# Softplus by ScalarE's own function ahead of a selective scan, and loops of the scan written out

## The edit

Three things change. Softplus is one ScalarE activation out of PSUM into `xd`, with the bias inside; Abs, Exp, the squares, the factors, the relu and the addition go, and with them the buffers that they shared with the normed tiles (`h` and `nb` become buffers of their own, `nb` of 12 tiles instead of 8). The order of the work on TensorE, ScalarE and VectorE ahead of the scan is another: the modulation is split into `centre` and `shift`, the squares, roots and evictions interleave otherwise, the third and fourth chunk's convolution and Silu stand among the first chunks' delta, and the C products and the turns of B take banks of `ps_i`. Delta and the turns go by one channel group (512 wide) instead of two. In the scan, TensorE's and SyncE's loops are written out.

```diff
                         def delta_products(c):
                             pe.wait_ge(s_dtc, c + 1)
+                            if c == 0:
                                 pe.wait_ge(s_cp, NT)
+                            for m in range(ND):
+                                at = c * ND + m
+                                if at >= 2:
+                                    pe.wait_ge(s_dl, at - 1)
+                                nc.tensor.matmul(ps_x[:, at % 2, :], wdt[:, m * P:(m + 1) * P], dtb[0:DTR, chunk(c)],
+                                                 start=True, stop=True).then_inc(s_x, 1)
...
                         dt_products(0)
-                        delta_products(0)
-                        delta_products(1)
                         c_products(0)
                         turn_b(0)
+                        delta_products(0)
                         dt_products(1)
-                        delta_products(2)
+                        delta_products(1)
                         c_products(1)
                         turn_b(1)
-                        delta_products(3)
                         turn_du(0)
                         dt_products(2)
-                        delta_products(4)
-                        turn_du(1)
                         c_products(2)
                         turn_b(2)
-                        delta_products(5)
-                        turn_du(2)
+                        delta_products(2)
+                        turn_du(1)
                         dt_products(3)
-                        delta_products(6)
-                        turn_du(3)
+                        delta_products(3)
                         c_products(3)
                         turn_b(3)
-                        delta_products(7)
-                        turn_du(4)
-                        turn_du(5)
-                        turn_du(6)
-                        turn_du(7)
+                        turn_du(2)
+                        turn_du(3)
...
-                        def decay_base(v):
...
-                                nc.scalar.activation(e[:, j * BANK:(j + 1) * BANK], x[:, j, :], ACT.Abs,
-                                                     bias=chan[:, m0 + j, TAPS + 1:TAPS + 2]).then_inc(s_ab, 1)
-                            act.wait_ge(s_ab, 2 * v + 2)
-                            nc.scalar.activation(e[:], e[:], ACT.Exp, scale=-1.0).then_inc(s_ex, 1)
-
-                        def factor(v, i):
...
-                            nc.scalar.activation(square[k % 3][:], ex[v % 2][:], ACT.Square, bias=root[:, i:i + 1],
-                                                 scale=LOG1P[i][0]).then_inc(s_sq, 1)
+                        def softplus(c):
+                            for m in range(ND):
+                                at = c * ND + m
+                                act.wait_ge(s_x, at + 1)
+                                nc.scalar.activation(xd[:, m, chunk(c)], ps_x[:, at % 2, :], ACT.Softplus,
+                                                     bias=chan[:, m, TAPS + 1:TAPS + 2]).then_inc(s_dl, 1)
...
+                        silu(0)
+                        keep_in(3)
+                        keep_dt(0)
                         silu(1)
-                        keep_in(3)
...
+                        softplus(0)
+                        keep_dt(1)
+                        softplus(1)
+                        keep_c(1)
+                        keep_b(1)
+                        silu(2)
+                        keep_du(0)
+                        keep_dt(2)
                         silu(3)
...
+                        keep_c(2)
+                        keep_b(2)
+                        softplus(2)
+                        keep_du(1)
+                        keep_dt(3)
+                        softplus(3)
+                        keep_c(3)
+                        keep_b(3)
+                        keep_du(2)
+                        keep_du(3)
...
-                        def times(v, i):
...
-                            nc.vector.scalar_tensor_tensor(out=poly[:], in0=square[(v * NQ + i) % 3][:],
-                                                           scalar=LOG1P[i][2], in1=poly[:] if i else ex[v % 2][:],
-                                                           op0=ALU.add, op1=ALU.mult).then_inc(s_d, 1)
...
+                        convolve(0)
                         rms_mean(3)
                         rms_scale(3)
-                        dve.wait_ge(s_zero, 1)
-                        for c in range(CH):
-                            convolve(c)
...
+                        convolve(1)
+                        convolve(2)
+                        times_u(0)
+                        convolve(3)
+                        times_u(1)
+                        times_u(2)
+                        times_u(3)
...
                         for c in range(CH):
-                            with sp.Fori(0, NS - 2 * RN + 1, 2 * RN) as n:
+                            for n in range(0, NS, 2 * RN):
...
                             accumulate(k, 0, first=True)
-                            with pe.Fori(2, NS - 3, 2) as n:
+                            for n in range(2, NS - 3, 2):
                                 for q in range(2):
                                     b_products(c, n + (q + 1), 1 - q)
                                     accumulate(k + n + (q - 1), 1 - q)
```

More of the change, by code:

```diff
@@ L26 @@
 NEG = -1e30
[L29 to L42, removed]
 def adaln_mamba_moe(nc, t, out, dbg=None):
@@ L98, in adaln_mamba_moe @@
         chan = sb(whole, "chan", [P, ND, TAPS + 3])
-        root = sb(whole, "root", [P, len(LOG1P)])
         st = sb(whole, "st", [P, NTA * 6])
@@ L136, in adaln_mamba_moe @@
             ps_sim = psum(ph, "ps_sim", [P, BANK])
-            u_c, u_in, u_bc, u_small, u_root = (sem("su_c"), sem("su_in"), sem("su_cbc"), sem("su_small"),
-                                                sem("su_root"))
+            u_c, u_in, u_bc, u_small = sem("su_c"), sem("su_in"), sem("su_cbc"), sem("su_small")
             u_bank, u_mod, u_bn, u_var, u_std = (sem("su_bank"), sem("su_mod"), sem("su_bn"), sem("su_var"), sem("su_std"))
@@ L176, in _ @@
                 nc.gpsimd.memset(ident[:], 0.0).then_inc(u_ident, 1)
-                for i, (_, shift, _) in enumerate(LOG1P):
-                    nc.gpsimd.memset(root[:, i:i + 1], shift).then_inc(u_root, 1)
                 pool.wait_ge(u_ident, 1)
@@ L322, in adaln_mamba_moe @@
                     dtb = sb(ph, f"dtb{b}", [DTR + NS, T])
[L323 to L328, removed]
+                    HR = 3
+                    NBR = 12
+                    h = [sb(ph, f"h{b}_{p}", [P, TPC * C]) for p in range(HR)]
+                    nb = [sb(ph, f"nb{b}_{p}", [P, C]) for p in range(NBR)]
                     junk = sb(ph, f"junk{b}", [P, C])
[L330 to L333, removed]
                     c_out = [duT[0:NS, NT - 2 + p, :] for p in range(2)]
@@ L339, in adaln_mamba_moe @@
                     ps_d = psum(ph, f"ps_d{b}", [P, 2, BANK])
-                    ring = [ps_x, ps_i]
-                    DEEP = len(ring)
                     ps_n = [ps_t, ps_x]
                     (s_w, s_v, s_cen, s_h, s_sqn, s_ms, s_rt, s_nb, s_tr, s_cp, s_mm, s_xm, s_zero, s_cv,
-                     s_u, s_dt, s_cm, s_dtc, s_cc, s_x, s_ab, s_ex, s_rl, s_sq, s_d, s_du, s_bt, s_btc, s_tu, s_tuc) = (sem(f"c{b}_{n}") for n in
+                     s_u, s_dt, s_cm, s_dtc, s_cc, s_x, s_dl, s_du, s_bt, s_btc, s_tu, s_tuc) = (sem(f"c{b}_{n}") for n in
                              ("w", "v", "cen", "h", "sqn", "ms", "rt", "nb", "tr", "cp", "mm", "xm",
-                              "zero", "cv", "u", "dt", "cm", "dtc", "cc", "x", "ab", "ex", "rl", "sq", "d", "du",
+                              "zero", "cv", "u", "dt", "cm", "dtc", "cc", "x", "dl", "du",
                               "bt", "btc", "tu", "tuc"))
@@ L352, in chunk @@
                         return slice(c * BANK, (c + 1) * BANK)
[L354 to L362, removed]
                     block = ph.enter_context(nc.Block())
@@ L407, in dt_products @@
                             pe.wait_ge(s_u, (c + 1) * ND)
-                            if c:
-                                pe.wait_ge(s_btc, c)
+                            if c >= 2:
+                                pe.wait_ge(s_dtc, c - 1)
                             for m in range(ND):
-                                last = nc.tensor.matmul(ps_d[:, 0, :], wx[:, m, 0:DTR + NS], u[:, m, chunk(c)],
+                                last = nc.tensor.matmul(ps_d[:, c % 2, :], wx[:, m, 0:DTR + NS], u[:, m, chunk(c)],
                                                         start=(m == 0), stop=(m == ND - 1))
@@ L417, in c_products @@
                                 pe.wait_ge(s_cc, c)
+                            else:
+                                pe.wait_ge(s_xm, CH * ND)
                             for m in range(ND):
```

(187 more changed lines are left out.)

## The computation

```python
xn = _rmsnorm(x, norm_w)
xm, z = jnp.split(xn @ W_in.T, 2, axis=-1)
u = silu(causal_conv(xm, conv_w, 4 taps) + conv_b)
dt, Bm, Cm = jnp.split(u @ W_x.T, [64, 64 + 64], axis=-1)
delta = jax.nn.softplus(dt @ W_dt.T + b_dt)
# for each token t and each of the 64 states:
h = exp(delta_t * A) * h + (delta_t * u_t) * B_t
y_t = sum over states of h * C_t
out = ((y + u * Dp) * silu(z)) @ W_out.T
```

## Where the time went without the edit

| what | value |
|---|---|
| median of 3 runs | 4136.74 us (4136.32 to 4139.99) |
| the profiled execution | 4136.74 us, span 4134.9 us |
| busy: TensorE / VectorE / ScalarE / GpSimd | 3844.9 / 3477.7 / 2862.6 / 2354.9 us |
| VectorE busy in 400 to 600 us (in the scan) | 199.36 us, TensorE 194.48 us |
| first stage ahead of the scan (24 to 172 us), TensorE busy: input products L402 | 30.8 us |
| the same stage: dt and B products L411 | 14.5 us |
| the same stage: delta products L440 (two PSUM tiles) | 9.3 + 8.8 us |
| the same stage: turns of `u` L453, of B L427 | 13.1 us, 2.6 us |
| the same stage, ScalarE: Abs L566, Exp L569 | 5.2 + 5.0 us, 8.5 us |
| the same stage, ScalarE: one table load | 1283 ns |
| the last input product is evicted | 75.80 us from the start |
| granted clock of TensorE in 103 to 207 us / 400 to 600 us | 0.82 / 1.00 |

### Profiler output for the unedited kernel

One profiled execution on the slowest core, in us unless ns is written; L12 is line 12 of the kernel. 1 busy time (PEld: TensorE's weight loads), 2 busy tenths in 40 slices (PEclk: granted clock), 3 DMA queues, 4 the chain that ended last, 5 costly groups with the idle time before them and its releaser, 6 DMA issues. The chain is left out here.

```text
span 4134.9 us, 70143 instructions
## 1 busy us (share of the span) xinstructions
PE 3844.9 (93%) x25840; PEld 3165.1 (77%) x25840; DVE 3477.7 (84%) x4401; ACT 2862.6 (69%) x5797; POOL 2354.9 (57%) x550
## 2 busy tenths in 40 slices
PE   7699999999999876999999999998799989989999
PEld 3499999999999744999999999997455545556666
DVE  7899999999999888999999999997777556645443
ACT  5899999999999448999999999995111123333332
POOL 0299999999999401999999999995000000000000
PEclk8899999999999988999999999999799999999999
DMA  2122212221222201222222222222100000010000
GB/s 91 45 56 56 56 55 54 54 56 56 56 56 55 72 22 50 56 56 56 54 54 56 56 56 56 56 54 68 46 1 1 1 11 1 1 41 11 11 11 11
DMA packets 107324, 177.33 MB, mean 43 GB/s; under 512 B 9360, under 2 KB 31504, under 8 KB 107152
## 3 DMA queue, kind: packets, MB, share of 16 engines
q1 hardware_dynamic: 107152, 175.44, 16.4%
HBM read 161.78 MB, written 13.63 MB: 42 GB/s over the span
## 5 line engine op out<-in xcount | busy, mean ns | idle before, releaser
L895 POOL TENSOR_TENSOR hc<-hst,cbc 128x2048 f32<-128x2048 f32 x512 | 2333.6, 4558 | 519.1 <-DVE hst L915 517.5
L915 DVE TENSOR_TENSOR_SCAN hst<-dA,hlast,dBu 128x512 f32<-128x512 f32 x2048 | 2432.2, 1260 | 12.5 <-PE dBu L804 9.2
L857 ACT ACTIVATE dA<-xd,a_neg 128x512 f32<-128x512 f32 x2048 | 1304.6, 708 | 0.0
L804 PE MATMUL dBu<-dg,duT 128*128 128x128 f32 x8192 | 1251.3, 275 | 0.0
L804 PEld LDWEIGHTS dBu<-dg,duT 128*128 128x128 f32 x8192 | 1078.1, 192 | 0.0
L812 PE MATMUL yT<-ident,hc 128*128 128x128 f32 x8192 | 981.3, 273 | 8.4 <-POOL hc L895 8.4
L812 PEld LDWEIGHTS yT<-ident,hc 128*128 128x128 f32 x8192 | 914.4, 141 | 9.3 <-POOL hc L895 9.3
L802 PE MATMUL dBu<-ident,dBT 128*128 128x128 f32 x4096 | 811.9, 280 | 80.3 <-DVE hst L915 52.4
L849 ACT ACTIVATE dBT<-duT,bT 128x512 f32<-128x512 f32 x1024 | 684.2, 715 | 132.0 <-PE dBu L804 131.1
L802 PEld LDWEIGHTS dBu<-ident,dBT 128*128 128x128 f32 x4096 | 489.8, 141 | 178.4 <-DVE hst L915 166.1
L1195 PE MATMUL psq<-wq,n1T 128*128 128x384 f32 x1024 | 349.0, 492 | 5.9 <-DVE q_acc L1350 5.6
(11 more groups left out here) (225 smaller groups left out, 2704.7 us busy)
## 6 DMA issues: line engine op xcount, KB each, us to landing
cbc<-c_dram SPq DMA_DIRECT2D x256, 512.0 KB, 4.9
u_dram<-u SPq DMA_DIRECT2D x8, 1024.0 KB, 4.5
ur<-u_dram SPq DMA_DIRECT2D x8, 1024.0 KB, 6.7
resid<-in_x SPq DMA_DIRECT2D x8, 512.0 KB, 7.3
w<-in_w SPq DMA_DIRECT2D x4, 1024.0 KB, 9.9
out<-resid SPq DMA_DIRECT2D x8, 512.0 KB, 2.9
wq<-in_qkv SPq DMA_DIRECT2D x6, 512.0 KB, 7.3
wmod<-in_wmod SPq DMA_DIRECT2D x1, 1536.0 KB, 6.6
```

What stands on the lines that cost most here:

```text
L804: last = nc.tensor.matmul(dst, duT[:, c * TPC + i, cols], dg[q][:, i - NC, :], start=True, stop=True)
L857: nc.scalar.activation(dA[k % 2][:, m, :], xd[:, m, c * BANK:(c + 1) * BANK], ACT.Exp, scale=a_neg[:, m, n:n + 1]).then_inc(s_dA, 1)
L895: nc.gpsimd.tensor_tensor(hc[w][:], hst[k % HR][:], cbc[r][:, w, :].unsqueeze(1) .to_broadcast([P, ND, BANK]), ALU.mult).then_inc(s_hc, 1)
L915: nc.vector.tensor_tensor_scan(hst[k % HR][:, m, :], dA[q][:, m, :], dBu[f][:, j, :], hlast[:, m, n:n + 1], ALU.mult, ALU.add).then_inc(s_ ...
```

## Expected

VectorE was taken to bound the scan, which gives next to nothing; ahead of it, between 30 and 54 us earlier, 40 to 41 us per sequence were taken, 81 us for two: 4056 us, range 4025 to 4088.

## Timing with the edit

Change in run time: -0.85%.

The changed kernel took 4101.1 us (median of 4 runs, 4098.26 to 4103.51) against 4136.53 us before: 35.4 us less, ratio 0.9915, 95% interval 0.9904 to 0.9927. The profiled execution took 4103.51 us (span 4101.6 us; before 4134.9).

What follows compares the result with a forecast made beforehand.

Steps and rivals of the forecast that it cites:

- about 81: Ahead of the scan: total gain in us, taken as 40 to 41 us per sequence for two sequences.
- the forecast's own sum of 144 us: First scan's start with TensorE all at the low clock: 70 + 67 + 7 us, in place of 174.3, 30 us earlier.
- the scan gives nothing: Scan: VectorE sets the pace, so writing out TensorE's and SyncE's loops gives back next to nothing.
- VectorE's and ScalarE's share: Ahead of the scan, per sequence: VectorE loses 61 us; ScalarE swaps 34.6 us of squares, Abs and Exp for 16 Softplus.
- the last input product near 70 us instead of 76: Ahead of the scan: the new order lets the last input product end near 70 us instead of 76.
- 67 us "at the low clock": Ahead of the scan: TensorE's dt, C, delta products and turns still take 67 us at the low clock they had.
- 54 us to be had at the full one: Ahead of the scan: with denser TensorE work at full clock, ScalarE's and VectorE's chain ends near 120, 54 us earlier.
- The prediction's poor case: Ahead of the scan: TensorE all at the low clock, first scan near 144 us, 30 us earlier than 174.3.
- The rival for a slower kernel: Scan: TensorE's written-out code loads too slowly, 0.7 us per step, costing 195 us, about 4250 us; chance of slower 0.04.

## Review

### Why the prediction was wrong

The kernel became faster, as forecast, but by 35.4 us and not by about 81; 4101.1 us lie above the range of 4025 to 4088 us.

**The main cause.** Softplus by ScalarE's function took 61 us of VectorE's work out of each stage ahead of the scan, but the stage became only 13.5 us shorter (149.3 to 135.8 us in each sequence). TensorE became the limit: after the last input product it does the dt, C, delta products and the turns in one order, and was busy with them for 65.6 of 73.1 us. And the last input product came 7 us later than before (82.4 against 75.6 us), because ScalarE's root of the fourth chunk (the square root in its norm) waited 8.27 us for a mean that VectorE takes behind its first convolution, with two evictions behind that root. Taking C from one of its four products alone (the other three left out) cut TensorE's busy time there by 11.7 us and the stretch by 8.1 us, and the kernel took 4084.8 us. Moving only that root behind the evictions brought the kernel to 4075.8 us, 25.4 us less.

**Where the forecast lost its time.** It put the first scan near 134 us (40.5 us ahead of 174.3); it came at 161.5 us. Of these 27.7 us, 12.4 are the last input product (82.4 us for 70), 6.1 the work behind it (73.1 us, 7.5 of them TensorE's waits, for a sum of 67 without waits), less 1.0 for the way from there to the scan (6.0 us for 7), and 10.2 the step from the forecast's own sum of 144 us down to 134 in hope of a higher clock. Of the measured gain 6.9 us, in the two output stages of unchanged code, were forecast by no step: luck.

**Right: the scan gives nothing.** It was said that writing the loops out gives next to nothing, since VectorE had 12.5 us of idle time in all before 2048 scans. Each scan stage took 1217.8 us before and after. The loops alone, in the kernel before, made it 5.3 us faster (4131.3 us), but in stages of unchanged code, such as the first output stage (86.98 against 90.30 us, where TensorE's granted clock was higher, 0.84 against 0.70 at its start). The changed kernel's two output stages are 6.9 us shorter, also at a higher granted clock (0.94 against 0.90 over the first). Why the clock stood otherwise there is open.

**Right in size: VectorE's and ScalarE's share.** 61 us of VectorE go, added up from single instructions (its busy time in the first stage fell from 125.6 to 68.9 us), though VectorE had not run without a break, as was said: before the change it was busy for 67.3 of the 77.8 us from 88.1 to 165.9 us, with 7.1 us of waits for ScalarE's squares. A Softplus was put at about 0.7 us; it took 687 ns, and the two loads of its table in a stage 1283 ns each. The Trainium skill (ScalarE activation tables: per-element evaluation and per-set limits, section "What a function is on this engine") states that functions in different sets are one table load of 1283 ns apart, and that with the same operands an activation costs the same whichever table is read. The trace agrees: 1283 ns a load, and 687 ns for Softplus out of PSUM, against 681 ns (the mean of 686 and 676) for Abs of the same shape and bias before.

**Wrong: the last input product near 70 us instead of 76.** It ended at 82.4 us. The step read the new order as an earlier start and missed that a root in ScalarE's order waits for VectorE's work behind a convolution. With the root moved behind those evictions the last input product ended at 74.4 us, with ScalarE's and VectorE's order of the kernel before at 75.6. This step failed by 12.4 us. Moving the root brought the first scan forward by more than the product, 17.1 us: 8 us by the product and 9 us because the following work ran at a mean granted clock of 0.97 instead of 0.84 (64.0 against 73.1 us). Why the clock was higher is open: with the two engines' order of the kernel before, where that wait is gone as well, the same work ran at 0.90 and took 68.7 us.

**Wrong: 67 us "at the low clock", and 54 us to be had at the full one.** The 67 us of TensorE behind the input products were taken as work at the low one of its two levels, 1.2 GHz; at the full one, 2.4 GHz, TensorE was to be out of the way and the stage to end near 120 us. They were a mixture already: 65.2 us busy at a mean granted clock of 0.80 before. There eight records of C products took 5.97 us at one place (granted clock 0.60) and 3.65 us at another (1.00):

```profile
84.62 5.97 PE L419 MATMUL ps_d<-u,wx 128*64 128x512 f32 x8
...
98.95 3.65 PE L419 MATMUL ps_d<-u,wx 128*64 128x512 f32 x8
```

The Trainium skill (TensorE: Matmul & The Clock Gate, section "What's actually happening") states that the array's clock passes through a gate set by how busy the engine has lately been, with 1.2 and 2.4 GHz as its two states. The two durations agree with it, 5.97 us being a run that is mostly at the lower level. At 0.97 the same work still took 64.0 us, 56.1 of them busy, so there was little left for the clock to give. With the root moved the first scan came at 144.3 us: 74.4 (the end of the last input product) + 64.0 (the work behind it) + 5.9 (from there to the scan). No run came below that. The prediction's poor case was 144 us as well, but by luck: it added 70 + 67 + 7 for a TensorE all at the low clock, and the run needed its 64.0 us at nearly the full one. Nothing in the runs bears out an earlier end.

**The rival for a slower kernel** was a TensorE that waits for its written-out code in the scan. The scans kept their time to 0.1 us, with 3.38 MB of instructions on one queue in place of 0.97.

### What to carry to other kernels

When an engine is relieved, sum the next engine's work from the last point at which it can start, with its waits, and price it from rows whose clock you have looked up: here TensorE took 64 us at nearly the full clock (56 busy) behind the last input product, however much VectorE saved. When an order is changed, go through each in-order engine for a wait that stands ahead of evictions: moving one root, which waited for work behind a convolution, gave 25 us in the two sequences together.

### What the runs showed of the hardware that was not expected

Behind a TensorE pause of 7.46 us the next eight records took 6.45 us (granted clock 0.56) instead of 3.70. A pause did not always do this: with the root moved, a pause of 3.76 us was followed by 16 records in 7.13 us in the first sequence, and in the second by the same 16 in 9.98 us:

```profile
1483.51 9.98 PE L364 MATMUL ps_i<-xnT,win 128*128 128x512 f32 x16 [3.76 <-ACT xnT L470]
```

And the clock fell without a pause: in the changed kernel it was 1.00 from 64 to 92 us and 0.50 from 94 to 100 us, though TensorE was busy for 12.04 of the 12.6 us from 82.4 to 95.0 us, last with the delta products. What decides this is open.

Stages of unchanged code, the output stages, differed by 3.3 to 3.5 us between the profiled executions of the kernel before and the changed one (with the loops alone written out, by 3.3 and 5.6 us), with the granted clock in them (0.90 over the first one before, 0.94 in the changed kernel, 0.93 with the loops alone).
